# Second attention: maxima of unit 3 before the finishing, stream addition and normalisation factors of five steps on GpSimd

## The chip, the core and the metric

The kernel runs on one core of a Trainium2 chip. The metric is the device time of one execution in microseconds, as the median of several runs. The core has five engines that run their own instruction streams and wait for each other through semaphores: TensorE (PE, matrix products), VectorE (DVE), ScalarE (ACT), GpSimd (POOL) and SyncE (SP, which here issues most transfers).

## The reference

Two layers over 16 sequences of 256 tokens with 128 channels:

```
x  = x + attention0(layernorm(x)) + experts0(layernorm(x))      # 8 experts, top 1, capacity 512
xn = layernorm(x)
x  = x + attention1(xn) + experts1(xn)
attention1: 16 heads of 8 channels; each query sees 38 earlier offsets (0..32, 48, 64, 96, 128, 192)
            softmax(q k * scale + pos_bias[offset, head]); out = (attention * sigmoid(gate)) Wout + bout
experts1:   8 experts with hidden width 512, top 2 by softmax, and one shared expert
layernorm:  (x - mean) / sqrt(var + 1e-5), no learned factors
```

All is float32. The result must agree with the reference within a small error.

## The kernel before

The tokens lie in SBUF as X, 32 tiles of 128 tokens. A *step* is four tiles (512 tokens, two sequences); there are 8 steps per layer (NS = 8), and steps 8 to 15 are those of the second layer. The text calls step NS + k "step k". Sequences of the second attention are worked on one after the other, two to an iteration of `body1`: iteration `at` = 0 to 7, and in it the halves u = 0 and u = 1.

For each sequence and each of five *units* TensorE makes the scores (`score1`, L1578) in the one PSUM buffer psS[1]; VectorE adds a bias table while it copies them to SBUF (`add_bias`, L966 and L972); ScalarE takes the exponential (`exps1`, L1437); TensorE multiplies by the values (`weigh`, L1615). The next unit's scores may be written only when VectorE has read the ones before, through the semaphore `biased`. Ahead of a sequence its row maxima are needed: TensorE computes the scores in another form (`rank`, L1818 to L1828, two banks for each unit), VectorE reduces them (`maxima`, L981), combines them (`negate`), TensorE and ScalarE turn them, and SyncE moves them into the query buffer (L360). This runs one sequence ahead. A rank bank is used again after the maxima three banks before were taken (semaphore `maxed`). After a sequence VectorE turns and divides the heads (`finish`, L717 to L732), TensorE multiplies by the output matrix (`out_project`, L1624), and VectorE adds it to X (`add_out`, L743).

Between these stand the preparations of later steps. For step k the expert output of the first layer, gathered by GpSimd into acc (`gather0`, L573), is scaled by its gate and added to X (`stream`, L893), then the statistics are taken (`moments_of`, L665 to L674), GpSimd takes the power -1/2 of the variance (`power`, L500), and a Newton step and the shift follow (`normalise` on VectorE, L680 to L690). ScalarE writes the normalised tokens XN (L1260), TensorE transposes them (`turn`, L1524), and projects them to queries, keys and values. Queries and keys are split into three bfloat16 parts: ScalarE makes the first, VectorE the rest (`split`, L698), GpSimd the other two (`low`, L505 and L507).

The order on every engine is written out by hand, and each engine takes its stream in order. In iteration `at`, half u = 0 prepares step 2 at + 3 and half u = 1 step 2 at + 4: steps 3 and 4 in iteration 0, 5 and 6 in iteration 1, step 7 in the first half of iteration 2. Steps 1 and 2 are prepared ahead of the loop, with the same functions. The split stands only in u = 0, of iterations 0 to 5. TensorE computes rank unit 3 of u = 1 behind other work: behind the transposition of normalised tokens in iterations 0 to 2, behind the gating logits in 3, behind a token count in 4.

Of the kernel before, what the change touches and what calls it, by code (L numbers as in the profile page):

```python
# [23 lines left out]
ST = 4  # L24
# [41 lines left out]
def build(nc, x, wqkv0, wout0, wg0, w_exp0, b_exp0, wqkv1, bqkv1, wout1, bout1, wgate1, bgate1, pos_bias,  # L66
# [9 lines left out]
    with ctx:  # L76
# [3 lines left out]
        def sem(name):  # L80
            return ctx.enter_context(nc.semaphore(name))
# [130 lines left out]
        gate_ps, gate_read, eg_out = sem("gate_ps"), sem("gate_read"), sem("eg_out")  # L212
        ranked, maxed, neg_done, negT_ps, negT_done = sem("ranked"), sem("maxed"), sem("neg_done"), sem("negT_ps"), sem("negT_done")
        neg_step, lined, bias_added = sem("neg_step"), sem("lined"), sem("bias_added")
        combined, bias_step = sem("combined"), sem("bias_step")
        ONEHOT_AT, SHIFTED_AT, PLACED_AT, BOTH_AT, SECOND_AT, PLACED1_AT = 6, 7, 16, 38, 39, 46
        WT1 = 5
# [257 lines left out]
        def _(pool):  # L475
# [139 lines left out]
            power(NS + 2)  # L615
            gather0(4)

            def scatter1(start, end):


                if start == 0:
                    pool.wait_ge(xn_done, 2 * NS)
                    pool.wait_ge(spare_in, 64)
                    pool.wait_ge(slots_done, 1)
                for t in range(start, end):
                    for k in range(2):
                        pool.indirect_dma_start(x_slots, bass.IndirectOffsetOnAxis(ap=slots_at[:, k, t:t + 1], axis=0),  # L627
                                                XN[:, t, :], None).then_inc(slots_in, 16)

            def body1(s, first, last):  # L630
# [2 lines left out]
                    low(s + 2)  # L633
                for step in (2 * at + 3, 2 * at + 4):
                    if step < NS:
                        power(NS + step)
                        if step + 2 < NS:
                            gather0(step + 2)
                if at == 5:
# [15 lines left out]
        def _(dve):  # L655
# [442 lines left out]
            def body1(s, first, last):  # L1098
                n = 2 * s
                at = s - NS  # L1100
                for u in range(2):
# [11 lines left out]
                    add_bias(n + u, 1)  # L1113
                    if u == 0 and s + 2 < 2 * NS:
                        split(s + 2)
                    if not (first and u == 0):
                        finish(1 - u, n + u - 1)
                    if ranks:
                        maxima(m, 3)
                    if u and at == 3:  # L1120
                        turn_logits()
                        choose_first()
                    if u and at == 4:
                        places1()
                    if ahead < 2 * NS:
                        stream(ahead - NS)
                        moments_of(ahead)
                    add_bias(n + u, 2)
                    if u and at == 4:
# [4 lines left out]
                    if not (first and u == 0):  # L1134
                        add_out(n + u - 1)
                    add_bias(n + u, 3)
                    if ahead < 2 * NS:
                        normalise(ahead)
                    if u == 0 and at == 5:
                        blocks()  # L1140
                    add_bias(n + u, 4)
# [922 lines left out]
```

## Time and profile before

| | us |
|---|---|
| median of 3 runs | 963.07 (962.39 to 965.37) |
| the profiled execution | 964.8 |
| its span | 963.0 |
| busy: TensorE, VectorE, ScalarE, GpSimd | 716.9, 587.3, 363.7, 307.3 |

The span is from the first to the last instruction that the profiler recorded. Busy time is the sum of the time in which an engine worked. The chain that ended last, followed back from the last instruction, is made up of TensorE 28%, VectorE 23%, GpSimd 14%, DMA 12%, 10% in which an engine waited for nothing that the profile shows, and SyncE's queue 8%. The page's groups give the count of a line's instructions and their mean; a timeline row gives the start, the length and the line.

### The profile page before, as it was taken

Reading aid. Unit: us, or ns where it says so; the run is one execution under the profiler, and the core shown is the slowest. Engines: PE = TensorE matmul, PEld = TensorE weight load, DVE = VectorE, ACT = ScalarE, POOL = GpSimd, SP = SyncE. Lnnn points to the kernel's source line nnn. Section 1 sums busy time; section 2 is a strip of 40 time slices with the busy share of each in tenths; the row PEclk is TensorE's granted clock in tenths of the full one; section 3 lists DMA queues with packets and bytes.
Section 4 is the critical chain, followed back from the end, with each engine's and each line's share of the span. In section 5 each row is a group of like instructions: output and inputs, shape, how many; then the busy total and the mean of one; then the engine's idle time right before and its main releaser. Section 6 shows DMA issues by size and latency. Waiting matters only on the chain.

```text
span 963.0 us, 21737 instructions
## 1 busy us (share of the span) xinstructions
PE 716.9 (74%) x8338; PEld 519.0 (54%) x8338; DVE 587.3 (61%) x1443; ACT 363.7 (38%) x600; POOL 307.3 (32%) x313
## 2 busy tenths in 40 slices
PE   4576578486746778687977767787589999999970
PEld 2354355355523455555654545565368888886640
DVE  5466888656843597968788888988512222221432
ACT  4576354445521334332432323333233333333320
POOL 7133088832352232201010106775000000004775
PEclk8668797889955588776787978878799999999995
DMA  7899737486139225243333324521126666661222
GB/s 200 193 209 220 137 86 172 124 213 133 47 86 190 62 48 147 76 100 101 53 84 58 78 50 116 105 70 45 56 66 196 189 186 195 191 202 58 85 74 74
DMA packets 103565, 114.98 MB, mean 119 GB/s; under 512 B 12014, under 2 KB 90332, under 8 KB 100316
## 3 DMA queue, kind: packets, MB, share of 16 engines
q1 hardware_dynamic: 96060, 97.05, 41.6%
q0 software_dynamic: 7424, 16.79, 5.9%
q8 instruction: 57, 0.93, 0.4%
q14 instruction: 24, 0.20, 0.1%
HBM read 72.47 MB, written 46.18 MB: 123 GB/s over the span
## 4 chain that ended last, share of the span: by engine, by line
PE 28%; DVE 23%; POOL 14%; DMA 12%; issue 10%; SPq 8%; ACT 4%; POOLq 0%; DVEq 0%; ACTq 0%
POOL tables L650 6%; DVE wide_all L972 6%; DMA tables<-in_L_ffn_w 5%; PE psN L2013 4%; POOL x_slots L547 4%; PE psS L1578 4%; PE psN L1615 3%; DVE granules L981 3%; DMA tables<-scr_line 2%; PE psA L1530 2%; SPq L335 2%; PE psS L1818 2%; ACT XN L1260 2%; DMA qs<-mT 2%; PE psS L1824 1%
## 5 line engine op out<-in xcount | busy, mean ns | idle before, releaser
L1437 ACT ACTIVATE wide_all<-wide_all 128x1024 f32<-128x1024 f32 x80 | 84.5, 1057 | 205.7 <-DVE wide_all L972 193.1
L1578 PE MATMUL psS<-qs,ks 48*64 48x256 bf16 (+7 forms) x2048 | 119.7, 262 | 47.2 <-DVE wide_all L972 33.4
L1578 PEld LDWEIGHTS psS<-qs,ks 48*64 48x64 bf16 (+1 forms) x2048 | 96.8, 122 | 90.7 <-DVE wide_all L972 40.8
L712 DVE SCALAR_TENSOR_TENSOR wide_all<-wide_all,cap 128x1024 f32<-128x1024 f32 x80 | 104.6, 1326 | 47.8 <-ACT wide_all L1305 46.4
L650 POOL DMA_INDIRECT tables<-y_slots,slots_at x64 | 61.1, 954 | 227.5 <-DMA y_slots<-tables 208.3
L1615 PE MATMUL psN<-wide_all,vals 128*32 128x192 f32 (+3 forms) x2048 | 110.6, 355 | 21.7 <-DVE wide_all L712 15.7
L1305 ACT ACTIVATE wide_all<-psS 128x1024 f32<-128x1024 f32 x80 | 80.8, 1022 | 60.3 <-PE psS L1578 59.1
L972 DVE TENSOR_TENSOR wide_all<-psS,tables 128x512 f32<-128x512 f32 (+2 forms) x192 | 86.3, 505 | 27.0 <-PE psS L1578 27.0
L1500 ACT ACTIVATE wide_all<-psS,tables 128x256 f32<-128x256 f32 x160 | 62.8, 474 | 104.3 <-PE psS L2003 52.7
L1615 PEld LDWEIGHTS psN<-wide_all,vals 128*32 128x32 f32 x2048 | 63.3, 126 | 57.4 <-DVE wide_all L712 17.0
L505 POOL CAST q_parts<-q_rest 128x512 bf16<-128x512 f32 x16 | 10.8, 674 | 241.7 <-DVE q_rest L698 188.6
L981 DVE TENSOR_REDUCE granules<-psS 128x8 f32<-128x512 f32 x107 | 71.9, 685 | 18.2 <-PE psS L1824 17.5
L2013 PE MATMUL psN<-tables,wide_all 128*128 128x128 f32 x640 | 78.7, 277 | 0.0
L2003 PE MATMUL psS<-tables 128*128 128x256 f32 x320 | 75.6, 380 | 0.9 <-DVE tables L1170 0.9
L2013 PEld LDWEIGHTS psN<-tables,wide_all 128*128 128x128 f32 x640 | 74.5, 192 | 0.6
L1818 PE MATMUL psS<-ks,qs 48*64 48x192 bf16 (+3 forms) x684 | 49.9, 263 | 28.4 <-DVE granules L981 22.5
L627 POOL DMA_INDIRECT x_slots<-XN,slots_at x64 | 62.0, 969 | 19.4 <-issue 19.4
L2003 PEld LDWEIGHTS psS<-tables 128*128 128x128 f32 x320 | 57.9, 191 | 7.4 <-DVE tables L1170 1.2
L1818 PEld LDWEIGHTS psS<-ks,qs 48*64 48x64 bf16 x684 | 30.9, 120 | 43.4 <-DVE granules L981 25.7
L1183 DVE COPY tables<-psN 128x256 f32<-128x256 f32 x40 | 17.0, 425 | 58.2 <-PE psN L2013 58.2
L547 POOL DMA_INDIRECT x_slots<-XN,slots_at x32 | 41.0, 1280 | 33.8 <-issue 33.6
L1260 ACT ACTIVATE XN<-X,shift,rstd 128x128 f32<-128x128 f32 x64 | 26.2, 481 | 43.4 <-DVE shift L690 43.4
(247 smaller groups left out, 1153.4 us busy)
## 6 DMA issues: line engine op xcount, KB each, us to landing
tables<-in_L_ffn_w SPq DMA_DIRECT2D x80, 256.0 KB, 2.8
qs<-scr_q SPq DMA_DIRECT2D x32, 384.0 KB, 5.5
ks<-scr_k SPq DMA_DIRECT2D x32, 384.0 KB, 9.8
scr_q<-q_parts SPq DMA_DIRECT2D x32, 192.0 KB
scr_k<-k_parts SPq DMA_DIRECT2D x32, 192.0 KB
tables<-x_slots SPq DMA_DIRECT2D x40, 128.0 KB, 2.2
y_slots<-tables SPq DMA_DIRECT2D x40, 128.0 KB, 2.8
scr_q<-q_parts SPq DMA_DIRECT2D x32, 128.0 KB
```

What stands on the lines that cost most here:

```text
L547: pool.indirect_dma_start(x_slots, bass.IndirectOffsetOnAxis(ap=slots0_at[:, t:t + 1], axis=0), XN[:, t, :], None).then_inc(slots0_in, 16)
L650: pool.indirect_dma_start(picked[:, t, k, :], None, y_slots, bass.IndirectOffsetOnAxis(ap=slots_at[:, k, t:t + 1], axis=0))\
L712: dve.scalar_tensor_tensor(out=to, in0=to, scalar=CLIP_LO, in1=top, op0=ALU.max, op1=ALU.min).then_inc(clipped, 1)
L972: last = dve.tensor_tensor(to[:, :, at:at + width], psS[1][:, :, at:at + width], key_table[:, p0:p0 + 3:2, 0:width], ALU.add)
L981: dve.tensor_reduce(out=granules[:, 16 * i + 8 * w:16 * i + 8 * (w + 1)], in_=rank_bank(unit).rearrange("p (g c) -> p g c", c=BLK), axis=A ...
L1305: act.activation(probs[i].rearrange("p (a c) -> p a c", a=2), psS[(UNITS * n + i) % 2][:], ACT.Exp, scale=SCALE).then_inc(exp_done, 1)
L1437: act.activation(probs[i], probs[i], ACT.Exp).then_inc(exp_done, 1)
L1578: last = pe.matmul(ps[r:r + BLK, w, at:at + width], kb[r:r + rows, p, t0 + BLK * b:t0 + BLK * (b + 1)], qb[r:r + rows, p, t0 + BLK * b:t0 ...
L1615: last = pe.matmul(psN[u][VW * g:VW * (g + 1), to:to + width], vals[n % VB][:, b, p, :], probs[i][:, from_:from_ + width], start=(k == 0 a ...
L1818: pe.matmul(bank[r:r + BLK, at:at + width], qb[r:r + HROWS, p, t0 + BLK * b:t0 + BLK * (b + 1)], kb[r:r + HROWS, p, t0:t0 + width], start= ...
L2003: pe.matmul(psS[u][:, c // 2, c % 2 * SLOTS:(c % 2 + 1) * SLOTS], block_bufs["w1", u][:, c * P:(c + 1) * P], block_bufs["xT", u], start=Tr ...
L2013: last = pe.matmul(psN[u][:, t * D:(t + 1) * D], wide[u][:, c * SLOTS + t * P:c * SLOTS + (t + 1) * P], block_bufs["w2", u][:, c * D:(c + ...
```

## The change

Three edits. First, in each half of `body1`, VectorE takes the maxima of unit 3 before the finishing of the sequence before, not after it. Second, the stream addition of steps 3 to 7 moves from VectorE to GpSimd, as four scalings of acc in place and one addition into X; VectorE waits for it ahead of the statistics. Third, the normalisation factors of the same steps move to GpSimd, behind the power; the shift is made in two instructions there. On GpSimd all this stands in `body1` behind `low(s + 2)`: the stream addition, the power, the factors, and then the gathers of the step after the next. Steps 0 to 2 keep VectorE's functions.

```diff
@@ GpSimd
+            def stream(at):
+                pool.wait_ge(yg_in[at % 2], 64 * (at // 2 + 1))
+                pool.wait_ge(streamed, at)
+                for t in range(ST):
+                    last = pool.tensor_scalar(acc[at % 2][:, t, :], acc[at % 2][:, t, :], gate0[:, at * ST + t:at * ST + t + 1], None,
+                                              ALU.mult)
+                last.then_inc(scaled, 1)
+                pool.wait_ge(scaled, at - 2)
+                rows = X[:, at * ST:(at + 1) * ST, :]
+                last = pool.tensor_tensor(rows, rows, acc[at % 2][:], ALU.add)
+                last.then_inc(streamed, 1)
+
+            def normalise(step):
+                tiles, group = group_tiles(step), group_of(step)
+                pool.wait_ge(pow_done, group + 1)
+                pool.tensor_tensor(newton[:, tiles], rstd0[:, tiles], rstd0[:, tiles], ALU.mult).then_inc(newt, 1)
+                pool.wait_ge(newt, 4 * group + 1)
+                pool.tensor_tensor(newton[:, tiles], newton[:, tiles], var_eps[:, tiles], ALU.mult).then_inc(newt, 1)
+                pool.wait_ge(newt, 4 * group + 2)
+                pool.tensor_scalar(newton[:, tiles], newton[:, tiles], -0.5, 1.5, ALU.mult, ALU.add).then_inc(newt, 1)
+                pool.wait_ge(newt, 4 * group + 3)
+                pool.tensor_tensor(rstd[:, tiles], rstd0[:, tiles], newton[:, tiles], ALU.mult).then_inc(newt, 1)
+                pool.wait_ge(newt, 4 * group + 4)
+                pool.tensor_tensor(newton[:, tiles], moments[:, tiles, 0], rstd[:, tiles], ALU.mult).then_inc(scaled_mean, 1)
+                pool.wait_ge(scaled_mean, step - NS - 2)
+                pool.tensor_scalar(shift[:, tiles], newton[:, tiles], -1.0, None, ALU.mult).then_inc(normal_at, 1)
...
                 for step in (2 * at + 3, 2 * at + 4):
                     if step < NS:
+                        stream(step)
                         power(NS + step)
+                        normalise(NS + step)
                         if step + 2 < NS:
                             gather0(step + 2)
@@ VectorE, body1
                     if u == 0 and s + 2 < 2 * NS:
                         split(s + 2)
+                    if ranks:
+                        maxima(m, 3)
                     if not (first and u == 0):
                         finish(1 - u, n + u - 1)
-                    if ranks:
-                        maxima(m, 3)
...
                     if ahead < 2 * NS:
-                        stream(ahead - NS)
+                        dve.wait_ge(streamed, ahead - NS + 1)
                         moments_of(ahead)
                     add_bias(n + u, 2)
...
                     add_bias(n + u, 3)
-                    if ahead < 2 * NS:
-                        normalise(ahead)
```

## Rows read from the trace of the kernel before

**Rows 1.** Busy time of each engine in iteration 1: us, busy (instructions), clock, DMA share.

```profile
382.00:434.00 52.00, 39.86 (x562) 26.91 (x558) 42.37 (x120) 19.91 (x30) 9.48 (x10) 0.77 0.38 102
```

**Rows 2.** Timeline of VectorE, iteration 0: start us, us, instruction [idle before <-releaser].

```profile
340.05 0.87 DVE L665 BATCH_NORM_STATS2 stats<-X 128x6 f32<-128x128 f32 x4
...
356.03 0.71 DVE L717 STREAM_TRANSPOSE heads_T<-psN 128x512 f32<-128x512 f32 x1
...
358.57 0.68 DVE L981 TENSOR_REDUCE granules<-psN 128x8 f32<-128x512 f32 x1
359.50 0.69 DVE L981 TENSOR_REDUCE granules<-psS 128x8 f32<-128x512 f32 x1 [0.25 <-PE psS L1824]
...
361.27 0.87 DVE L665 BATCH_NORM_STATS2 stats<-X 128x6 f32<-128x128 f32 x4
```

**Rows 3.** Timeline of TensorE, second half of iteration 0.

```profile
357.69 0.64 PE L1824 MATMUL psN<-tables,two_ident 128*64 128x256 bf16 x6
...
358.82 0.64 PE L1824 MATMUL psS<-tables,two_ident 128*64 128x256 bf16 x6
...
364.09 1.06 PE L1578 MATMUL psS<-qs,ks 51*64 51x256 bf16 x12 [1.50 <-DVE wide_all L972]
```

**Rows 4.** Timeline of GpSimd, iterations 0 and 1.

```profile
338.46 1.15 POOL L507 TENSOR_TENSOR k_parts<-k_rest,k_parts 128x512 bf16<-128x512 f32 x1
...
346.72 0.95 POOL L573 DMA_INDIRECT acc<-y_slots,slots_from  x1 [0.30 <-issue]
...
386.34 1.15 POOL L507 TENSOR_TENSOR k_parts<-k_rest,k_parts 128x512 bf16<-128x512 f32 x1
391.62 1.04 POOL L500 TENSOR_TENSOR rstd<-var_eps,minus_half 128x4 f32<-128x4 f32 x1 [4.13 <-DVE var_eps L674]
```

**Rows 5.** Timeline of VectorE, first half of iteration 1.

```profile
390.05 0.87 DVE L665 BATCH_NORM_STATS2 stats<-X 128x6 f32<-128x128 f32 x4
...
396.20 1.35 DVE L972 TENSOR_TENSOR wide_all<-psS,tables 128x512 f32<-128x512 f32 x3
...
398.53 1.29 DVE L966 TENSOR_TENSOR wide_all<-psS,tables 128x512 f32<-128x512 f32 x2
```

**Rows 6.** Timeline of TensorE, first halves of iterations 1 and 5.

```profile
397.85 0.64 PE L1578 MATMUL psS<-qs,ks 51*64 51x128 bf16 x16
...
587.26 0.64 PE L1818 MATMUL psN<-ks,qs 48*64 48x128 bf16 x8 [4.10 <-DVE granules L981]
```

**Rows 7.** Timeline of ScalarE, iteration 1.

```profile
405.50 1.63 ACT L1260 ACTIVATE XN<-X,shift,rstd 128x128 f32<-128x128 f32 x4
```

**Rows 8.** GpSimd's groups, mean ns of one; then line L507, ns min/median/max.

```profile
L488 POOL CAST ident<-ident 128x128 bf16<-128x128 f32 x1 | 0.3, 279 | 0.0
...
L507 POOL TENSOR_TENSOR k_parts<-k_rest,k_parts x16: 1151/1152/2092, 17.7 to 585.2; 128x512 bf16<-128x512 f32 x16
```

**Rows 9.** VectorE: line L732, ns min/median/max; then its timeline in iteration 5.

```profile
L732 DVE SCALAR_TENSOR_TENSOR heads<-heads_T,bcol,eg x16: 483/485/854, 358.2 to 693.9; 128x256 f32<-128x256 f32 x16
...
585.75 0.85 DVE L732 SCALAR_TENSOR_TENSOR heads<-heads_T,bcol,eg 128x256 f32<-128x256 f32 x1
...
592.33 0.42 DVE L743 TENSOR_TENSOR X<-X,psB 128x256 f32<-128x256 f32 x1 [0.74 <-PE psB L1624]
```

**Rows 10.** Timeline of VectorE, second halves of iterations 3 and 4.

```profile
508.41 0.71 DVE L828 STREAM_TRANSPOSE acc<-psA 128x512 f32<-128x512 f32 x1
...
556.94 0.15 DVE L814 COPY totals_last<-psB 128x8 f32<-128x8 f32 x1
```

**Rows 11.** Timeline of TensorE, second halves of iterations 2, 3 and 4.

```profile
463.00 0.64 PE L1824 MATMUL psS<-tables,two_ident 128*64 128x256 bf16 x6
...
466.69 1.06 PE L1578 MATMUL psS<-qs,ks 51*64 51x256 bf16 x12
...
506.10 0.41 PE L1824 MATMUL psS<-tables,two_ident 128*64 128x256 bf16 x6
...
553.85 0.41 PE L1824 MATMUL psN<-tables,two_ident 128*64 128x256 bf16 x6
```

More of the change, by code:

```diff
@@ L214, in build @@
         neg_step, lined, bias_added = sem("neg_step"), sem("lined"), sem("bias_added")
+        scaled, scaled_mean = sem("scaled"), sem("scaled_mean")
         combined, bias_step = sem("combined"), sem("bias_step")
```

## The prediction

> **What bounds the kernel now.** I read the page's chain and busy shares, then the busy time of the stretch that the change touches, then the timelines of VectorE, TensorE, ScalarE and GpSimd side by side. The second attention runs from about 320 to 695 us, in eight iterations with two halves each (u = 0 and u = 1). In a typical iteration VectorE (DVE) is busy 42.4 of 52 us [rows 1]: the fullest engine, but with holes of 10 us. So the question is whether the moved work stands on a stretch without holes. The decisive spot in each half is the bias addition of score unit 2, right behind the statistics: TensorE (PE) waits 1.50 us for DVE at 364.09, until that addition is done, before it starts the product of unit 3 [rows 3]. What delays this addition delays everything behind it.
>
> **Sum, part by part.** Times are from one profiled execution (964.8 us, span 963.0); the median of the runs is 963.07, and I carry the difference over to that.
>
> *The normalisation factors, five steps.* Five small DVE instructions leave each step, between the end of the bias addition of unit 3 at 396.20 + 1.35 = 397.55 and the start of the next one at 398.53, 0.98 us [rows 5]. But that next addition (unit 4) needs the product at 397.85, which ends at 398.49 [rows 6] and could only start after the addition of unit 3. The factors are computed in the time that PE takes; without them DVE waits there. The other four steps have the same shape, so I count 0. On GpSimd six instructions take their place behind the power (1.04 us at 391.62 [rows 4]). No row shows such a product on 128x4 there. Above, I bound each by the power itself, 1.04; below, by nothing, so 0 to 6.2 us for the six, and I take 0.25 each, 1.5 us, near the 0.28 us of GpSimd's small conversion [rows 8]. The factors are then ready at 394.2; ScalarE's normalisation reads them at 405.50 [rows 7]. Even 6.2 us end at 398.9. The gathers queued behind end some 5 us after them, with the addition that reads that buffer over 20 us away. It costs nothing.
>
> *The stream addition where u = 1 (steps 4 and 6).* Removed are four DVE instructions between the second maxima, 359.50 + 0.69 = 360.19, and the statistics at 361.27: 1.1 us per step [rows 2]. GpSimd is free well before (the gathers of the step before end at 346.72 + 0.95 = 347.67 [rows 4]), so no wait appears. Alone this is worth 2.2 us.
>
> *The stream addition where u = 0 (steps 3, 5, 7).* GpSimd must first finish low(), which starts when the split is done and ends at 338.46 + 1.15 = 339.61 and 386.34 + 1.15 = 387.49 [rows 4]; only then come four scalings and an addition. No row has either in float32. For a scaling of 128x128 I take the conversion's 0.28; bounds are half of it, as neighbours overlap, and a quarter of the longest 128x512 subtraction, 2.09 / 4 = 0.52 [rows 8]. For the addition of 128x512 I take the subtraction's usual 1.15, with 2.09 above. With 0.13 for two waits: 1.12 + 1.15 + 0.13 = 2.40 us, bounds 1.84 and 4.3. The Trainium skill (GPSIMD Engine Reference, Engine selection) says that one-input work on GpSimd is roughly line-rate and two-input work about twice as slow as on VectorE. By that the scalings would go near the lower bound and the sum would be some 1.5 us smaller; no row here shows a scaling. Step 3: statistics can start at 339.61 + 2.40 = 342.0, against 340.05 today [rows 2]: +1.95. Steps 5 and 7: DVE arrives at 388.9 and finds the rows at 387.49 + 2.40 = 389.9, against 390.05 today [rows 5]: -0.15 each, -0.3 together.
>
> *Maxima of unit 3 before the finishing, u = 0.* Today PE waits 4.10 us for those maxima [rows 6] before rank unit 4 and the values. They come 3.4 us earlier, but PE then stops at the product of unit 3, which needs the addition of unit 2, and that keeps its place on DVE. With streaming (iterations 1, 2) nothing is won. Without it (3, 4, 5), the last instruction of the finishing moves from 585.75, beside low(), to 586.95, behind low(), and takes 0.48 instead of 0.85 us [rows 9]: -0.37. As the values are done, product and output product follow the addition at once, and the wait of 0.74 us at 592.33 [rows 9] may shrink to 0.5: -0.4, -0.4, -0.5 in the three. Iteration 6 has no low(): -0.25. Sum -1.5.
>
> *The same order, u = 1.* Here the maxima are not ready. In the first three iterations PE first transposes normalised tokens that ScalarE delivers late, and rank unit 3 is complete at 357.69 + 0.64 = 358.33 and 358.82 + 0.64 = 359.46 [rows 3]. Today DVE fills that time with the finishing, 356.03 to 358.57 (2.54 us), and is through with the two maxima at 360.19 [rows 2]. Afterwards it stands idle from 356.1 to 358.3, is through with the maxima at the same 360.19, and only then pays the 2.54. Behind the wait are queued the finishing, the statistics and the addition of unit 2, and PE waits for that.
> - iteration 0: 360.19 + 2.54 = 362.73 for the statistics, against 361.27, the 1.1 saved already off: +1.4.
> - iteration 1: the same pattern at 407 to 412 us, with the same distances: +1.5.
> - iteration 2, nothing streamed: the second product ends at 463.00 + 0.64 = 463.64, so maxima to 464.33, finishing to 466.87, addition to 468.22; PE wanted to start at 466.69 [rows 11]: +1.5.
> - iteration 3: the logits stand ahead of the rank; its second half ends at 506.10 + 0.41 = 506.51 [rows 11], maxima to 507.2, finishing to 509.7, where the transposition of the logits started at 508.41 [rows 10]: +1.3.
> - iteration 4: the token counts stand ahead; 553.85 + 0.41 = 554.26 [rows 11], maxima to 554.95, finishing to 557.5, against 556.94 [rows 10]: +0.55.
> - iterations 5 and 6: the products are ready when DVE comes: 0.
>
> Sum +6.25.
>
> **Total:** 0 + 1.95 - 0.3 - 1.5 + 6.25 = +6.4 us: 971.2 for this execution, 963.07 + 6.4 = 969.4 for the median. It is slower although DVE gets about 10 us less work. The 2.2 us of u = 1 are inside the +1.4 and +1.5.
>
> What I can't size is TensorE's clock. The granted clock averages 0.77 of full speed in iteration 1 [rows 1], and six equal rank products take 0.64 us at one place and 0.41 at another [rows 3, 11]. Idle time now falls elsewhere. I allow 0.5 us to either side for seven halves, about 3 us.
>
> **Rivals.**
> 1. *DVE's work is the bound.* Then what leaves DVE leaves the time: five stream additions at 1.1 and five groups of factors at 0.9, 10 us, and the 1.5 of u = 0: 963.1 - 11.5 = 951.6. For it: DVE busy over 80% [rows 1]. Against it: PE's product ends when the factors do [rows 5, 6]. Chance 0.07.
> 2. *The u = 1 order costs nothing,* because rank unit 3 stands ready when DVE arrives. This is the mechanism of the other side: its place is the wait for unit 3 in iterations 0 to 4, and it decides once that product ends less than 0.6 us behind the addition of unit 1. Then the 6.25 goes and the 2.2 come in: 6.4 - 6.25 - 2.2 = -2.1, 961.0, with some 1.5 to either side. Against it: the 2.3 us from 356.03 to 358.33 [rows 2, 3]. Chance 0.13.
> 3. *TensorE's clock stays up in u = 0,* as the hole of 4.10 us shrinks: the products behind it, some 3.3 us on the path, get a third shorter (0.41 for 0.64), 1.1 us in seven halves: 8 us back, 961.4. Against it: a hole of 3 us remains, now ahead of the product of unit 3. Chance 0.06.
> 4. *GpSimd is slow in float32,* a stream of 4.3 us: steps 3, 5 and 7 cost 1.9 more each, 975. Chance 0.06.
>
> The forecast keeps 0.68.
>
> **The numbers.** 0.3% (2.9 us, about what a measurement of this kernel tells from no change) sets the borders at 960.2 and 966.0. Faster: rival 1 whole, 0.05 of rival 2, 0.03 of rival 3: 0.15. Same: 0.08 and 0.03 of these two and 0.03 from the forecast's tail: 0.14. Slower: 0.71. The forecast's own range is 966.5 to 974 (the clock and the stream's bounds). To hold 8 in 10 it reaches down over rivals 2 and 3 in part: 961 to 974.
>
> **What would show it.** Right, if in the first three u = 1 halves DVE waits about 2.2 us for the first product of rank unit 3, directly behind the addition of unit 1; if in step 3 it waits some 4 us for GpSimd's addition and in steps 5 and 7 about 1; if it waits 0.7 to 1.0 us ahead of the unit 4 addition where the factors were. Wrong, if DVE enters those maxima in u = 1 without a wait, if GpSimd's stream takes far from 2.4 us, or if PE's products behind the hole in u = 0 run at the short durations.

## The result, and the profile after

The changed kernel takes 975.53 us in the median of 4 runs (972.73 to 979.79), against 963.42 for the kernel before beside it. The ratio is 1.0142, 95% interval 1.0104 to 1.0180, or +13.7 us (+10.0 to +17.3). In what follows a ratio is turned into us with 963 us, and its interval stands in brackets. It is slower, as forecast, but by twice the +6.4 us, and outside the range of 961 to 974.

The page after, its busy line, chain, and costliest group:

```profile
PE 718.2 (73%) x8338; PEld 519.0 (53%) x8338; DVE 577.5 (59%) x1398; ACT 364.3 (37%) x600; POOL 330.9 (34%) x368
...
PE 32%; DVE 21%; POOL 16%; issue 10%; DMA 9%; SPq 7%; ACT 4%; DVEq 0%; POOLq 0%; ACTq 0%
...
L1608 PE MATMUL psS<-qs,ks 48*64 48x256 bf16 (+7 forms) x2048 | 122.7, 267 | 87.1 <-DVE wide_all L1004 74.7
```

VectorE lost 9.8 us of work (587.3 before) and GpSimd gained 23.6. TensorE's scores now wait 74.7 us for VectorE's bias additions, where the page of the kernel before has 33.4. So less work on VectorE, and more waiting for it: what matters is where its instructions stand. Of VectorE's timeline, the waits that the prediction had named, in iterations 0 and 1 (the number in brackets is the idle time before the row, and who ended it):

```profile
343.33 0.87 DVE L697 BATCH_NORM_STATS2 stats<-X 128x6 f32<-128x128 f32 x4 [5.57 <-POOL X L629]
...
351.04 1.29 DVE L998 TENSOR_TENSOR wide_all<-psS,tables 128x512 f32<-128x512 f32 x2 [1.16 <-PE psS L1608]
...
362.86 0.69 DVE L1013 TENSOR_REDUCE granules<-psN 128x8 f32<-128x512 f32 x1 [2.09 <-PE psN L1854]
363.99 0.69 DVE L1013 TENSOR_REDUCE granules<-psS 128x8 f32<-128x512 f32 x1 [0.44 <-PE psS L1854]
364.60 0.71 DVE L749 STREAM_TRANSPOSE heads_T<-psN 128x512 f32<-128x512 f32 x1
...
367.13 0.87 DVE L697 BATCH_NORM_STATS2 stats<-X 128x6 f32<-128x128 f32 x4
...
397.12 0.87 DVE L697 BATCH_NORM_STATS2 stats<-X 128x6 f32<-128x128 f32 x4 [2.49 <-POOL X L629]
...
406.14 1.29 DVE L998 TENSOR_TENSOR wide_all<-psS,tables 128x512 f32<-128x512 f32 x2 [1.52 <-PE psS L1608]
```

All are at the places forecast. In the u = 1 halves of iterations 1 and 2 the wait for rank unit 3 is 1.63 us, somewhat short of the 2.2 that I gave. The new order in u = 1 shows as 2.09 us of idle time directly behind the addition of unit 1, then the maxima, and only then the finishing, which stood ahead of them in [rows 2]. The factors have gone and TensorE's product (1.16 and 1.52 us) stands where they were ([rows 5, 6]). But the two waits for GpSimd's addition (5.57 and 2.49) are longer than the 4 and 1 that I gave. GpSimd's own timeline tells why:

```profile
338.45 1.15 POOL L508 TENSOR_TENSOR k_parts<-k_rest,k_parts 128x512 bf16<-128x512 f32 x1
339.59 2.37 POOL L624 TENSOR_SCALAR acc<-acc,gate 128x128 f32<-128x128 f32 x4
342.04 1.26 POOL L629 TENSOR_TENSOR X<-X,acc 128x512 f32<-128x512 f32 x1
344.90 1.05 POOL L501 TENSOR_TENSOR rstd<-var_eps,minus_half 128x4 f32<-128x4 f32 x1 [1.60 <-DVE var_eps L706]
346.03 0.20 POOL L636 TENSOR_TENSOR newton<-rstd 128x4 f32<-128x4 f32 x1
...
347.44 0.24 POOL L646 TENSOR_SCALAR shift<-newton 128x4 f32<-128x4 f32 x1
```

The four scalings take 2.37 us, 0.59 each, where I had 0.28; the addition 1.26, where I had 1.15. From 339.60, when low() ends (the same time as in [rows 4]), to 343.30 are 3.7 us, not 2.40. In step 5 the scalings take 2.52. The factors take from 346.03 to 347.68, 1.65 us for the 1.5 that I took.

The second attention is read in halves, from one output addition (`add_out`) to the next. This table is worked out from the starts of those rows, each kernel less the kernel before, one profiled execution each. That of the changed kernel is the slowest of its four (979.79 us), and its whole span is 15.0 us longer than before. e1 to e12 are kernels of the experiments below:

```
 half (iteration, u)    0,0+1  1,0   1,1   2,0   2,1   3,0   3,1   4,0   4,1   5,0   rest   sum
 prediction              3.35 -0.15  1.50 -0.15  1.50 -0.40  1.30 -0.40  0.55 -0.50 -0.25   6.4
 after                   5.30  1.26  0.77  1.23 -0.56 -0.31  1.47  1.71  0.52 -0.36  2.58  13.6
 e1  (order, all)        2.32  0.92  2.45  0.13 -0.74 -1.00  1.29  1.37  0.52  0.07  0.00   7.3
 e3  (order, u = 0)      0.05 -0.18 -0.10 -0.13 -2.01 -0.59 -0.01  0.33  2.33 -0.82  3.47   2.3
 e11 (order, u = 1, 0-2) 2.29  1.10  4.43 -0.83 -0.43 -0.02  0.00  0.00  0.00  0.01 -0.04   6.5
 e12 (order, u = 1, 3-4) 0.03  0.00  0.70 -0.82 -2.15 -1.31  1.30  3.62  0.50 -1.15  0.72   1.4
```

With 1.3 us more in each u = 0 half that waits for GpSimd's stream, the prediction's line would be 4.65, 1.15, 1.50, 1.15 up to half (2,0), where the trace has 5.30, 1.26, 0.77, 1.23. The halves (3,1) and (4,1) agree to 0.2 us. Two don't: (2,1) has -0.56 for 1.50, and (4,0) +1.71 for -0.40.

A single half proves little, though. e12 has no edit before (3,1), and yet its four halves ahead of that one are +0.70, -0.82, -2.15 and -1.31. e11, with nothing moved to GpSimd, has +1.10 in (1,0), nearly the 1.26 of the changed kernel. What is different from run to run there, these traces don't show. The waits in the rows above are the firmer evidence.

### The profile page after: what moved, and what is told of

Same layout as the page of the kernel before. It is cut to its first block, busy times and chain, and to the rows that moved or that the text cites. A ratio compares the mean times of both kernels' runs of the same rounds, so it can differ in the third digit from the quotient of the medians.

```text
span 978.0 us, 21747 instructions
## 1 busy us (share of the span) xinstructions
PE 718.2 (73%) x8338; PEld 519.0 (53%) x8338; DVE 577.5 (59%) x1398; ACT 364.3 (37%) x600; POOL 330.9 (34%) x368
## 4 chain that ended last, share of the span: by engine, by line
PE 32%; DVE 21%; POOL 16%; issue 10%; DMA 9%; SPq 7%; ACT 4%; DVEq 0%; POOLq 0%; ACTq 0%
POOL tables L682 6%; DVE wide_all L1004 6%; PE psN L2043 5%; PE psN L1645 4%; PE psS L1608 4%; POOL x_slots L548 4%; DMA tables<-in_L_ffn_w 4%; DVE granules L1013 3%; PE psS L2033 2%; PE psS L1848 2%; PE psS L1854 2%; SPq L336 2%; PE psA L1560 2%; ACT XN L1290 2%; DMA tables<-scr_line 2%
## 5 line engine op out<-in xcount | busy, mean ns | idle before, releaser
L1608 PE MATMUL psS<-qs,ks 48*64 48x256 bf16 (+7 forms) x2048 | 122.7, 267 | 87.1 <-DVE wide_all L1004 74.7
L1608 PEld LDWEIGHTS psS<-qs,ks 48*64 48x64 bf16 (+1 forms) x2048 | 99.3, 125 | 130.0 <-DVE wide_all L1004 82.1
L744 DVE SCALAR_TENSOR_TENSOR wide_all<-wide_all,cap 128x1024 f32<-128x1024 f32 x80 | 101.4, 1285 | 48.9 <-ACT wide_all L1335 48.8
L1645 PE MATMUL psN<-wide_all,vals 128*32 128x64 f32 (+3 forms) x2048 | 115.6, 366 | 18.1 <-DVE wide_all L744 13.5
L1004 DVE TENSOR_TENSOR wide_all<-psS,tables 128x512 f32<-128x512 f32 (+2 forms) x192 | 86.2, 504 | 23.4 <-PE psS L1608 23.3
L1848 PE MATMUL psS<-ks,qs 48*64 48x192 bf16 (+3 forms) x684 | 48.4, 257 | 12.8 <-issue 7.0
L1848 PEld LDWEIGHTS psS<-ks,qs 48*64 48x64 bf16 x684 | 30.0, 117 | 27.9 <-issue 15.7
L1013 DVE TENSOR_REDUCE granules<-psN 128x8 f32<-128x512 f32 x53 | 36.2, 684 | 10.7 <-PE psN L1854 10.0
```

What stands on the lines that cost most here:

```text
L744: dve.scalar_tensor_tensor(out=to, in0=to, scalar=CLIP_LO, in1=top, op0=ALU.max, op1=ALU.min).then_inc(clipped, 1)
L1004: last = dve.tensor_tensor(to[:, :, at:at + width], psS[1][:, :, at:at + width], key_table[:, p0:p0 + 3:2, 0:width], ALU.add)
L1013: dve.tensor_reduce(out=granules[:, 16 * i + 8 * w:16 * i + 8 * (w + 1)], in_=rank_bank(unit).rearrange("p (g c) -> p g c", c=BLK), axis=A ...
L1608: last = pe.matmul(ps[r:r + BLK, w, at:at + width], kb[r:r + rows, p, t0 + BLK * b:t0 + BLK * (b + 1)], qb[r:r + rows, p, t0 + BLK * b:t0 ...
L1645: last = pe.matmul(psN[u][VW * g:VW * (g + 1), to:to + width], vals[n % VB][:, b, p, :], probs[i][:, from_:from_ + width], start=(k == 0 a ...
L1848: pe.matmul(bank[r:r + BLK, at:at + width], qb[r:r + HROWS, p, t0 + BLK * b:t0 + BLK * (b + 1)], kb[r:r + HROWS, p, t0:t0 + width], start= ...
```

## Experiments: which part costs what

Each kernel ran beside the kernel before on the same chip, and its ratio is to that.

**e1, e2, e3: the order alone**, in all halves, in u = 1 only, in u = 0 only. The edit of e1 in the kernel before (e2 and e3 have a condition on u):

```diff
+                    if ranks:
+                        maxima(m, 3)
                     if not (first and u == 0):
                         finish(1 - u, n + u - 1)
-                    if ranks:
-                        maxima(m, 3)
```

> The kernel before with the maxima of unit 3 ahead of the finishing in all halves, nothing moved to GpSimd. Theory A (the order is paid in the u = 1 halves, because the rank products of unit 3 are late there): +2.5, +2.5, +1.5, +1.3 and +0.55 us in iterations 0 to 4, less 1.5 us in the u = 0 halves: +6.9 us. Rival B (the loss of the changed kernel is GpSimd's slow stream addition and what it drags along, the order is harmless): 0, at most -1.5 us.

> The kernel before with the new order in the u = 1 halves alone. Theory A: +8.4 us, the sum of its five terms, and VectorE waits about 2.2 us for the first rank product of unit 3 in iterations 0 to 2. Rival B: 0 us. If it is A but far from 8.4, the clock of TensorE or the reach of a delay is mis-sized.

> The kernel before with the new order in the u = 0 halves alone. Theory A: -1.5 us, from a finishing that no longer runs beside GpSimd's low() and an output product that comes 0.5 us sooner. Rival C (TensorE's clock stays at its upper level when the hole of 4.1 us is gone): -5 us or more. Rival D (the hole is only moved and the clock falls for longer): 0 to +3 us.

Measured: e1 975.59 us against 963.40, ratio 1.0116, +11.2 us (+7.0 to +15.3). e2 975.39, 1.0124, +11.9 (+7.6 to +16.2). e3 966.12, 1.0013, +1.3 (-1.7 to +4.1). So the order in u = 1 alone makes almost all of the loss, and the order in u = 0 gives nothing that can be seen, where I had -1.5 (which e3's interval still holds).

**e4: both moves to GpSimd, old order. e5: only the factors moved.** e4 is the changed kernel with the edit above undone; e5 also keeps VectorE's stream addition:

```diff
                     if step < NS:
-                        stream(step)
                         power(NS + step)
                         normalise(NS + step)
...
-                        dve.wait_ge(streamed, ahead - NS + 1)
+                        stream(ahead - NS)
```

> The changed kernel with the old order: only the stream addition and the factors are on GpSimd. With the 3.7 us that GpSimd's stream addition takes: step 3 +3.3, steps 5 and 7 +1.3 each, steps 4 and 6 -1.1 each, factors 0: +3.7 us. Rival B (nearly the whole loss of 12 us is here): +10 us or more. If VectorE's work were the bound: about -10 us.

> The kernel before with only the normalisation factors of the five steps on GpSimd. Theory A (they lie in the time that TensorE takes for the product of unit 4): 0 us, within 0.5; VectorE waits about 0.7 to 0.9 us more ahead of the additions of unit 4. Rival (VectorE's work is the bound): -4.5 us.

Measured: e4 964.93, ratio 1.0009, +0.9 us (-1.2 to +2.8); e5 962.99 against 963.23, 1.0000, 0.0 (-2.5 to +2.6). The factors are free, as forecast: what TensorE takes for the product of unit 4 was the bound there. The moves together are worth nothing, though they take 9.8 us off VectorE. That is rival 1 (VectorE's work is the bound, -11.5 us) refuted. The +3.7 us expected of e4 lies above its interval too. Yet in e4's trace VectorE waits for GpSimd's stream as in the changed kernel, 5.57, 2.43 and 2.40 us in steps 3, 5 and 7.

## Experiments: GpSimd's stream addition

**e7: one product in place of four scalings**, in the changed kernel, with the gates read along the channels by a stride of 0. **e8: the stream additions of steps 3, 5 and 7 ahead of low()** in GpSimd's order, in the changed kernel:

```diff
@@ e7
-                for t in range(ST):
-                    last = pool.tensor_scalar(acc[at % 2][:, t, :], acc[at % 2][:, t, :], gate0[:, ...], None, ALU.mult)
+                last = pool.tensor_tensor(acc[at % 2][:], acc[at % 2][:], gates, ALU.mult)
@@ e8
+                if 2 * at + 3 < NS:
+                    stream(2 * at + 3)
                 if s + 2 < 2 * NS:
                     low(s + 2)
                 for step in (2 * at + 3, 2 * at + 4):
                     if step < NS:
-                        stream(step)
+                        if step % 2 == 0:
+                            stream(step)
```

> The changed kernel with GpSimd's four scalings of 128x128 made one product of 128x512 with the gates spread over the columns. The addition of 128x512 took 1.26 us, so the product should take about 1.3 where the four scalings took 2.4: the stream addition is 1.1 us shorter and stands on the path in steps 3, 5 and 7. Theory A: 3 us below the changed kernel, about +9 against the kernel before. Rival (the wait for GpSimd is absorbed later): the same as the changed kernel, +12.

> The changed kernel with its new order kept, but GpSimd's stream addition of steps 3, 5 and 7 ahead of low(). Theory A: the waits for GpSimd go (in the changed kernel 5.6, 2.5 and 2.5 us), 10.6 us below the changed kernel; the order's price stays, so +1 to +4 us against the kernel before. Rival (the waits for GpSimd hid the order's price or the other way round): not more than 5 us below the changed kernel.

e7: 973.24, ratio 1.0096, +9.2 us (+5.1 to +13.5), 4.4 below the changed kernel. GpSimd's timeline of e7, and VectorE's row that waits for it:

```profile
340.01 1.04 POOL L624 TENSOR_TENSOR acc<-acc,gate 128x512 f32<-128x512 f32 x1
341.13 1.26 POOL L628 TENSOR_TENSOR X<-X,acc 128x512 f32<-128x512 f32 x1
...
342.43 0.88 DVE L696 BATCH_NORM_STATS2 stats<-X 128x6 f32<-128x128 f32 x4 [4.22 <-POOL X L628]
```

The stream now takes 2.4 us, just what the prediction had priced, and the wait is 4.22, just the "some 4 us" it gave. This is thus the change as I had costed it, and the interval of its +9.2 us holds the forecast's +6.4. The 1.3 us between, in three steps, are 3.9; measured are 4.4. Each of the two kernels has some 4 us to either side, and their difference 5.6, so the medians alone don't show that the slow scalings cost anything.

e8: 969.93, ratio 1.0066, +6.4 us (+3.2 to +9.5), 7.3 below the changed kernel. Neither expectation held: 10.6 us less was too much, 5 at most too little. The waits for the stream are gone in its trace, and the loss of the order stays.

**e10: as e8, with the old order. e9: as e8, with the new order in u = 0 only.**

```diff
@@ e10, against e8
-                    if ranks:
-                        maxima(m, 3)
                     if not (first and u == 0):
                         finish(1 - u, n + u - 1)
+                    if ranks:
+                        maxima(m, 3)
```

> The changed kernel with the old order and with GpSimd's stream addition of steps 3, 5 and 7 ahead of low(), where GpSimd is idle. No step then waits for GpSimd. Theory A: what VectorE spends on the five stream additions before (2.5 us in step 3, 1.1 in the four others) leaves the path: -6.5 us, so 957. Rival (the time is taken back by the next wait, or low() comes later and delays the queries and keys): 0 or slower.

> As the one with the old order and the stream addition ahead of low(), but with the maxima of unit 3 ahead of the finishing in the u = 0 halves. Theory A: 1.5 us below it, -8 us against the kernel before, 955. Rival (TensorE's clock decides over what the holes are worth): no clear difference to it.

e10: 956.99, ratio 0.9926, -7.1 us (-10.0 to -4.3). e9: 955.81, 0.9926, -7.1 (-9.5 to -4.7). Both are faster than both kernels. In e10's timeline of GpSimd and of VectorE the addition is ready 8 us ahead of the statistics, which no longer wait:

```profile
325.72 2.38 POOL L624 TENSOR_SCALAR acc<-acc,gate 128x128 f32<-128x128 f32 x4
328.18 1.26 POOL L629 TENSOR_TENSOR X<-X,acc 128x512 f32<-128x512 f32 x1
...
337.77 0.86 DVE L700 BATCH_NORM_STATS2 stats<-X 128x6 f32<-128x128 f32 x4
```

The same 0.59 us scalings are harmless here. The place in GpSimd's queue, not the price alone, made them costly: with the old order the earlier place is worth 0.9 + 7.1 = 8.0 us (e4, e10), with the new order 7.3 (the changed kernel, e8). e8 against e9 is again the order in u = 1: 6.4 + 7.1 = 13.5 us.

e9 against e10 also tells where the -1.5 us of u = 0 went. The same is seen in the changed kernel. TensorE's timeline, first half of iteration 4, first before, then after:

```profile
537.70 0.63 PE L1818 MATMUL psS<-ks,qs 48*64 48x128 bf16 x8 [4.10 <-DVE granules L981]
...
539.54 1.07 PE L1538 MATMUL psA<-wv,XNT 128*64 128x64 f32 x16
540.54 0.81 PE L1578 MATMUL psS<-qs,ks 51*64 51x256 bf16 x12
541.30 0.71 PE L1624 MATMUL psB<-wT,heads 128*128 128x128 f32 x4
541.95 1.07 PE L1615 MATMUL psN<-wide_all,vals 128*32 128x256 f32 x24
```

```profile
546.38 0.63 PE L1568 MATMUL psA<-wv,XNT 128*64 128x64 f32 x16
550.42 1.06 PE L1608 MATMUL psS<-qs,ks 51*64 51x256 bf16 x12 [3.41 <-DVE wide_all L1004]
552.17 1.23 PE L1654 MATMUL psB<-wT,heads 128*128 128x128 f32 x4 [0.69 <-ACT vals L1320]
553.33 1.94 PE L1645 MATMUL psN<-wide_all,vals 128*32 128x256 f32 x24
```

The hole of 4.10 us moved, as said, behind the values. But then the output product, which writes to psB, waits 0.69 us for ScalarE's copy of the values out of that bank (1.11 in e9), which I had taken as done; and it and the weighing behind it take 1.23 and 1.94 us where they took 0.71 and 1.07. The windows view has the granted clock of that stretch (the figure behind the five engines), before and after:

```profile
540.00:543.00 3.00, 3.00 (x55) 2.39 (x52) 2.81 (x13) 1.99 (x5) 0.00 (x0) 0.84 0.13 27
```

```profile
550.40:556.00 5.60, 4.89 (x52) 3.55 (x54) 4.01 (x14) 3.31 (x6) 0.00 (x0) 0.50 0.19 42
```

Before it is 0.84, after 0.50, the lower of its two levels (1.2 of 2.4 GHz). Before, unit 4 of the ranks and the values ran between the hole and these products (1.07 us for a row of sixteen value products); now they run ahead of the hole at 0.63, and the longer time falls on the products that the next addition waits for. That is 0.69 + 0.52 + 0.87 = 2.1 us on the path, against a forecast gain of 0.4, and the table has +1.71 there. e3 has the same rows (a wait of 1.11 us, then 1.22 and 1.94) and only +0.33 in this half, so 2.1 us is not a price that every trace shows.

## Experiments: the order in u = 1 is a delay of VectorE

**e11: the new order in u = 1 of iterations 0 to 2. e12: the same in iterations 3 and 4.** **e13: the old order, with idle work on VectorE** in u = 1 of iterations 0 to 2, as long as the finishing that the new order puts off:

```diff
@@ e11 (e12: at in (3, 4)), kernel before
+                    if ranks and (u == 1 and at < 3):
+                        maxima(m, 3)
                     if not (first and u == 0):
                         finish(1 - u, n + u - 1)
-                    if ranks:
+                    if ranks and not (u == 1 and at < 3):
                         maxima(m, 3)
@@ e13, kernel before, behind the maxima
+                    if u == 1 and at < 3:
+                        dve.wait_ge(heads_done, n + u)
+                        for i, width in enumerate((512, 512, 512, 256)):
+                            dve.transpose(heads_T[...][:, 0:width], cap[:, 0:width]).then_inc(held, 1)
+                            dve.wait_ge(held, 4 * at + i + 1)
```

> The kernel before with the new order only in the u = 1 halves of iterations 0 to 2. Theory A: +2.5 + 2.5 + 1.5 = +6.6 us, and about the same as the kernel with the known delay. Rival G (the order costs more than the delay of VectorE, through something else it holds up, such as the heads that TensorE waits for): clearly above the kernel with the known delay.

> The kernel before with the new order only in the u = 1 halves of iterations 3 and 4. Theory A: +1.3 + 0.55 = +1.9 us. If the first three and these two iterations together don't make the +12 of the order in all u = 1 halves (four runs, interval +7.6 to +16.2), that figure was high by chance or iterations 5 and 6 cost too.

> The kernel before, order and engines unchanged, with four idle transpositions on VectorE ahead of the stream addition in the u = 1 halves of iterations 0 to 2 (2.6 us each, as long as the finishing that the new order puts there; they write a buffer that is free at that point). It measures what a delay of known size at this spot costs at the end. Theory A (a delay there goes through one to one, less 0.7 us in iteration 2): +7.1 us. Rival E (each delay also makes TensorE idle and its clock fall, so that it grows on the way): +9 us or more. Rival F (part of it is taken up by later waits): under +5.

e11: 971.01 against 962.01, ratio 1.0096, +9.2 us (+5.9 to +12.5). e12: 968.28, 1.0058, +5.6 (+3.3 to +8.0). e13: 972.31, 1.0099, +9.5 (+6.1 to +13.0). e11 and e13 agree: the order does there what an idle delay does. All three lie above what I had added up, 6.6, 1.9 and 7.1 us, but only e12's interval leaves its sum out. That is what the rest had to explain.

**e18 and e19: e13 with two and with eight transposes**, for the slope:

> The kernel of e13 with two idle transposes in place of four in each of three halves: a delay of VectorE of 1.3 us instead of 2.4. P (the cost is the delay times a factor of 1.3, what e13's 9.5 us stand to its 7.1 of delay): 3.8 us of delay, +5 us. F (one for one, with a fixed addition of 2.5 us that has nothing to do with the size): +6.3 us. O (one for one, and the excess of e13 is scatter): +3.8 us.

> The kernel of e13 with eight idle transposes of 512 columns in each of three halves: 5.2 us of delay each, 15.6 us in all. P (factor 1.3): +20 to +21 us. F (fixed addition of 2.5 us): +18 us. O (one for one): +15.6 us.

VectorE's timeline in iteration 0 of e13, e18 and e19, the idle work itself (the other two iterations alike):

```profile
360.95 2.67 DVE L1124 STREAM_TRANSPOSE heads_T<-cap 128x512 f32<-128x512 f32 x4
```

```profile
358.10 1.45 DVE L1124 STREAM_TRANSPOSE heads_T<-cap 128x512 f32<-128x512 f32 x2
```

```profile
358.52 5.93 DVE L1124 STREAM_TRANSPOSE heads_T<-cap 128x512 f32<-128x512 f32 x8
```

With the 0.04 us to the next row, three times each, the delays are 8.1, 4.5 and 17.9 us (my expectations had 7.1, 3.8 and 15.6: I had left 0.7 us out of the first, and priced the transposes with their waits too low). Measured: e18 967.07 against 963.57, ratio 1.0043, +4.1 us (+2.0 to +6.3); e13 +9.5; e19 984.80, 1.0199, +19.2 (+15.7 to +22.6). The costs stand to the delays as 0.9, 1.2 and 1.1, and no interval excludes 1. The rivals are out on the measured delays: a fixed addition of 2.5 us asks 7.0 of e18, and a factor of 1.3 asks 23.3 of e19, both above the intervals (e13's own 1.2 would ask 21.5, which e19's interval holds). So theory O is borne out: a delay here passes into the time about one for one.

## Experiments: is TensorE's clock behind the rest?

In e12 it looks so. TensorE's timeline there, from the end of half (3,1) into (4,0), behind the later addition (in the kernel before, the same rows have an idle time of 5.27 us, and take 1.06, 1.13 and 1.02):

```profile
511.60 1.06 PE L1580 MATMUL psS<-qs,ks 51*64 51x256 bf16 x12 [6.95 <-DVE wide_all L972]
...
527.63 2.08 PE L1532 MATMUL psA<-XNT,wT 128*128 128x512 f32 x2
529.50 1.40 PE L1533 MATMUL psB<-XNT,wT 128*128 128x512 f32 x2
```

The last two rows take 1.3 us more together. The row of the windows view for this stretch of e12, then for the same work in the kernel before, has a granted clock of 0.70 against 0.81:

```profile
511.50:531.50 20.00, 18.10 (x207) 11.54 (x208) 13.48 (x34) 7.36 (x9) 0.00 (x0) 0.70 0.48 82
```

```profile
513.90:531.00 17.10, 15.69 (x208) 10.47 (x208) 13.36 (x35) 7.37 (x9) 0.00 (x0) 0.81 0.56 94
```

This half is 3.62 us longer than before, one in which e12 has no edit. But the longer hole is not what makes it. e2 has the same edit in iteration 3, the same hole, and short rows behind it. e19 has no edit after iteration 2, the shorter hole of the kernel before, and the long rows. TensorE's timeline in e2, then in e19:

```profile
518.04 1.06 PE L1580 MATMUL psS<-qs,ks 51*64 51x256 bf16 x12 [6.95 <-DVE wide_all L972]
...
532.48 1.12 PE L1532 MATMUL psA<-XNT,wT 128*128 128x512 f32 x2
```

```profile
527.38 1.06 PE L1584 MATMUL psS<-qs,ks 51*64 51x256 bf16 x12 [5.27 <-DVE wide_all L973]
...
543.31 2.08 PE L1536 MATMUL psA<-XNT,wT 128*128 128x512 f32 x2
```

Worked out as in the table, half (4,0) is +0.03 us in e2 and +3.43 in e19. So the order of iteration 3 doesn't bring this excess with it, and one trace of e12 doesn't tell what its median is made of.

To test the clock as a cause of the excess (theory C), **e14** puts idle products on TensorE in the hole of u = 0 of the kernel before, **e15** in the hole that the new order makes (with e11's order), **e16** in e10; **e17** is the kernel before once more:

```diff
@@ e14 (and e16, on e10), behind score1(n, 2) in u = 0
+                if at < 6:
+                    pe.wait_ge(rest_done, 2 * (s + 2) + 2)
+                    for _ in range(5):
+                        pe.matmul(psB[:], ident[:], cap[:], start=True, stop=True)
@@ e15 (on e11), ahead of score1(n + 1, 3) in u = 1
+                if at < 3:
+                    pe.wait_ge(xnT_done, NS + 2 * at + 4)
+                    for _ in range(3):
+                        pe.matmul(psA[:], ident[:], cap[:], start=True, stop=True)
```

> Kernel before, with five products more that nobody reads (128x512 of a constant) on TensorE in the first half of iterations 0 to 5, behind the second set of scores, where TensorE has its longest idle stretch there (5.3 us before the next products). They take some 2.8 us of it at the high clock. C (a longer idle stretch of TensorE lowers its granted clock, and the products behind it then run at twice their time): the products behind the stretch stay short in every iteration, and the time is 1 to 4 us below the kernel before. N (the clock doesn't hang on this stretch): within 1 us of the kernel before.

> The kernel of e11 (maxima of unit 3 ahead of the finishing in the second half of iterations 0 to 2; 971.01 us, +9.2 us) with three products that nobody reads on TensorE ahead of the next iteration's scores of unit 3, in the stretch that the new order makes longer. C (the excess of e11 over the +6.6 us of the chain is TensorE's clock behind the longer idle stretch): +6 to +7 us over the kernel before. N (the delay of VectorE is passed on one for one, and the rest is scatter or lies elsewhere): as e11, +9 us, or above it by what the products themselves take.

> The kernel of e10 (old order, factors and the addition of steps 3, 5 and 7 on GpSimd, ahead of its other work of the half; 956.99 us) with the idle products of e14. C: 1 to 4 us below e10, 953 to 956 us. N: as e10, 957 us.

> The kernel before once more, unchanged, as a second trace of it and as the scatter of a comparison with itself. Both theories: ratio 1.000. If TensorE's clock is the amplifier (C), the halves in which this trace is later than the first one are those with products at the lower clock; otherwise (N) the two traces agree within 1 us at every step of the second attention.

e14: 962.18 against 962.28, ratio 0.9987, -1.3 us (-3.7 to +1.1). e15: 976.31, 1.0139, +13.4 (+9.5 to +17.1). e16: 953.85, 0.9912, -8.5 (-11.9 to -5.1). e17: 962.60, 0.9994, -0.6 (-3.0 to +1.8).

e15 is where theory C had to show, and its two readings disagree. TensorE's timeline in iteration 0, first e11, then e15:

```profile
366.17 1.06 PE L1580 MATMUL psS<-qs,ks 51*64 51x256 bf16 x12 [4.05 <-DVE wide_all L972]
367.17 1.22 PE L1626 MATMUL psA<-wT,heads 128*128 128x128 f32 x4
368.32 1.80 PE L1617 MATMUL psN<-wide_all,vals 128*32 128x256 f32 x24
```

```profile
362.88 0.63 PE L1580 MATMUL psS<-qs,ks 51*64 51x256 bf16 x12
363.44 0.71 PE L1626 MATMUL psA<-wT,heads 128*128 128x128 f32 x4
364.09 1.07 PE L1617 MATMUL psN<-wide_all,vals 128*32 128x256 f32 x24
```

The windows view has a granted clock of 0.62 for e11's stretch and of 1.00 for e15's:

```profile
366.00:371.00 5.00, 4.82 (x64) 3.58 (x66) 4.72 (x19) 1.74 (x2) 3.86 (x4) 0.62 0.14 39
```

```profile
362.80:366.00 3.20, 2.75 (x45) 1.94 (x44) 3.03 (x12) 1.06 (x1) 2.56 (x3) 1.00 0.12 35
```

Kept busy, TensorE runs the products behind the hole in 2.4 us instead of 4.1. But the profiled execution was the shortest of six (968.09); the others took 971 to 979, and the median is above e11, not below. In this one trace the idle products hold up nothing: the scores start at 362.88, 0.11 us behind VectorE's addition, in e11 0.06 behind it. Why the other executions are longer stays open. C had +6 to +7 us here, which the interval leaves out, so it is not borne out for the time, though its effect on the rows is plain.

e14 doesn't decide for u = 0: its interval holds both the 1 to 4 us less of C and the no change of N. Its mean granted clock over the runs is 0.853, against 0.834 beside it, and the time is the same within 3.7 us. In its timeline the scores behind the hole take 0.63 us, but the next product waits for ScalarE, and the ones behind run long again:

```profile
389.66 0.63 PE L1578 MATMUL psS<-qs,ks 51*64 51x256 bf16 x12 [1.59 <-DVE wide_all L972]
391.41 1.22 PE L1624 MATMUL psB<-wT,heads 128*128 128x128 f32 x4 [1.11 <-ACT vals L1290]
392.56 1.94 PE L1615 MATMUL psN<-wide_all,vals 128*32 128x256 f32 x24
```

e16 can't be told from e10 (-8.5 and -7.1 us, intervals that overlap), though its 953.85 us lies in the 953 to 956 that C gave. It has the lowest median of all kernels run.

e17 shows the scatter. Its trace agrees with the first one's within 0.1 us in fifteen of the sixteen halves, and yet the kernel before, in its 125 runs in the experiments (e17's among them), took 956.1 to 969.5 us, half of them 961.1 to 964.8. Its time goes with the mean granted clock of the run (correlation -0.61): the median is 965.2 us in the 30 runs at 0.829 or less and 960.8 in the 32 at 0.840 or more. The changed kernel's four runs have 0.8305 in the mean against 0.834, worth 1.1 us by the slope of these runs (2.9 us for 0.01). So the clock can be a small part of the loss, not the main one. Even that is a correlation only: in e14 the clock is 0.019 higher, and the 5.5 us that the slope would give for it did not come. A single trace, of either kernel, can lie 4 us to either side in this stage (e5 has -4.2 us with a ratio of 1.0000).

## The prediction's steps, one by one

- **What bounds the kernel**: right. VectorE works 9.8 us less and the time grows; e13, e18 and e19 show that a delay ahead of the addition of unit 2 in u = 1 passes about one for one.
- **The factors, 0**: right. e5 has 0.0 (-2.5 to +2.6), and the six instructions took 1.65 us for 1.5. The waits of 1.16 and 1.52 us ahead of unit 4 are TensorE's product, somewhat longer than the 0.7 to 1.0 that I gave.
- **The stream in u = 0: the first step that failed.** The step was "for a scaling of 128x128 I take the conversion's 0.28". It is 0.59, above even the upper bound of 0.52 that I had set on it. The stream takes 3.7 us, 1.3 more than priced, in three steps: +3.9 us. e7, with the stream at the price I had used, takes 4.4 us less than the changed kernel (5.6 to either side). Rival 4 (a stream of 4.3 us, 975 us, chance 0.06) has the measured time, but by luck: by it the moves alone would cost 1.65 - 2.2 + 5.7 = +5.15 us, and e4 has +0.9 (-1.2 to +2.8). The row I took the price from is a conversion without a second operand, and one single short instruction; it bears little on a product with one factor for each partition. By the Trainium skill (GPSIMD Engine Reference, Engine selection), where one-input work is roughly line-rate, the scalings would have been near the lower bound; the measured 0.59 is against it, and the measurement decides. With the price measured, -2.2 for u = 1 and 1.65 + 3.9 for u = 0 would give +3.35, and e4's time has less. Its trace does have +3.62 us in the halves up to (2,0), but then 3.88 less in (2,1) and (3,0), where it has at most the factors moved. e12 has 3.46 less in the same two halves without any edit there, so it isn't the stream that gives this back; what does stays open.
- **The order in u = 0, -1.5: failed in its mechanism; the size is not settled.** The step was "as the values are done, product and output product follow the addition at once". They don't: the output product waits for ScalarE's copy out of psB, and the products that TensorE runs first behind its hole run long, now on the path. e3 has +1.3 (-1.7 to +4.1), e9 the ratio of e10. Each of the two leaves room for -1.5.
- **The order in u = 1: mechanism right, size short.** Without the 2.2 us of the moved stream inside it, the term was 6.25 + 2.2 = 8.45 us. e2 has 11.9, e8 against e9 13.5, and the changed kernel against e4 13.7 - 0.9 = 12.8, with the order in u = 0 in it. Each has some 4 us to either side; the last two leave 8.45 out, just. Half by half the waits are as worked out: (3,1) 1.30 in e12 for 1.3, (4,1) 0.50 for 0.55. The excess is clear in e12 alone, +5.6 (+3.3 to +8.0) for 1.85; iterations 0 to 2 have +9.2 (+5.9 to +12.5) for 6.6, which their interval holds. Its cause is open. I had named "idle time now falls elsewhere" and allowed 0.5 us for a half, and single halves do move by up to 3.6 us (e12, e19); but e2 and e19 show that the hole of iteration 3 doesn't decide it, and e15, made to take the clock's part away, came out above e11.
- **Together**: by the rows, 6.4 + 3.9 (scalings) + 1.5 (u = 0) gives +11.8, within the measured +10.0 to +17.3. The medians share the missed 7.3 us out otherwise: the moves have +0.9 (e4) for 1.65 - 2.2 = -0.55, so 1.5 of it, and the order has 12.8 for 8.45 - 1.5 = 6.95, so 5.8, with 2 us and 4 us to either side. Which terms are off is shown by the rows; how much of the loss each makes is not settled.
- **Rivals 1, 2 and 3** are out. 1 by e4. 2 by the 2.09 us in the trace and by e2. 3 (the clock stays up in u = 0): after the change the products behind the hole ran at 1.06, 1.23 and 1.94 us, the long times, and e3's interval leaves no room for 8 us.

## What to carry to other kernels

Work moved to a less busy engine gains only if it is placed in that engine's queue so that it is done before anyone waits: the same four scalings and addition, put ahead of GpSimd's low() and not behind it, took the kernel from 964.9 to 957.0 us with the old order of VectorE, and from 975.5 to 969.9 with the new one. An instruction moved forward on an engine that works in order brings its own wait forward with it; ask when its input is ready, and price what stands behind it at the full delay. And a half that differs between two traces is no proof of a cause: look whether a kernel without the edit shows the same. And before a price is taken from another instruction, look that it has the same operands; a short one of another kind isn't a bound.

## What the runs showed of the hardware

On GpSimd a scaling of 128x128 float32 by one factor for each partition took 0.59 us (2.37 to 2.52 for four in a row), about as long as `low`'s conversion of four times the columns (0.61). One product of 128x512 with the gate repeated by a stride of 0 did the work of the four in 1.04 us, less than half. An addition of two 128x512 float32 tiles took 1.26 us, and operations on 128x4 took 0.20. On TensorE, idle products that filled a hole raised the mean granted clock from 0.834 to 0.853, and the time changed by -1.3 us (-3.7 to +1.1). The same two products of 128x512 took 1.12 us in one kernel's trace and 2.08 in another's, in which the hole ahead of them was the shorter one (5.27 and not 6.95 us).
